# Expert tiles listed by batch class, and the attention of the first four batches woven into the last expert tiles

**Profile.** How to read it: one execution, slowest core, us unless ns; L and a number is a source line. 1 busy time by engine, 2 the same in 40 slices (tenths; PEclk the granted TensorE clock), 3 DMA queues, 4 the chain that set the end, 5 groups by cost and what they waited for, 6 DMA issues and landing times.

```text
span 397.5 us, 8573 instructions
## 1 busy us (share of the span) xinstructions
PE 334.9 (84%) x2572; PEld 306.0 (77%) x2572; DVE 264.8 (67%) x834; ACT 211.2 (53%) x429; POOL 175.4 (44%) x235
## 2 busy tenths in 40 slices
PE   3898899966748999799813999999978999999991
PEld 1797788865538999699813978888768999999891
DVE  3567877857724567666666579987786576667641
ACT  2357556535513454255303988887346676677330
POOL 0022776644462458534346676653232222333300
PEclk9999999989987999899965799999999999999998
DMA  8970001111223515112133000000000000000000
GB/s 280 432 282 1 23 31 32 39 50 40 69 82 81 175 54 161 48 53 55 36 102 129 2 0 2 2 3 0 2 2 0 2 15 14 13 11 2 22 20 16
DMA packets 17033, 23.71 MB, mean 60 GB/s; under 512 B 3424, under 2 KB 14176, under 8 KB 16208
## 3 DMA queue, kind: packets, MB, share of 16 engines
q1 hardware_dynamic: 13712, 17.97, 13.7%
q0 software_dynamic: 2272, 4.69, 3.5%
q10 hardware_dynamic: 1008, 0.53, 0.5%
HBM read 17.45 MB, written 6.73 MB: 61 GB/s over the span
## 4 chain that ended last, share of the span: by engine, by line
PE 62%; DVE 10%; issue 7%; POOL 2%; another core or an unknown queue 2%; ACT 2%; DMA 1%; DVEq 0%; POOLq 0%; ACTq 0%; SPq 0%
PE ps L1709 8%; PE ps L1710 8%; PE ps L1358 8%; PE ps L1360 6%; PE ps L1359 6%; PE ps L1558 5%; PE ps L1656 3%; PE ps L1750 3%; PE ps L1547 3%; PE ps L1671 2%; PE ps L1441 1%; PE ps L1683 1%; PE ps L1523 1%; PE ps L1617 1%
## 5 line engine op out<-in xcount | busy, mean ns | idle before, releaser
L1709 PE MATMUL ps<-sb_w_hi,sb_fh_hi 128*128 128x256 f32 x256 | 63.6, 286 | 0.9 <-POOL sb_w_lo L565 0.9
L1710 PE MATMUL ps<-sb_w_lo,sb_fh_hi 128*128 128x256 f32 x256 | 62.7, 283 | 0.0
L1709 PEld LDWEIGHTS ps<-sb_w_hi,sb_fh_hi 128*128 128x128 f32 x256 | 49.0, 192 | 1.4 <-POOL sb_w_lo L565 1.1
L1710 PEld LDWEIGHTS ps<-sb_w_lo,sb_fh_hi 128*128 128x128 f32 x256 | 49.1, 192 | 0.0
L565 POOL TENSOR_TENSOR sb_w_lo<-sb_x_in,sb_w_hi 128x256 fp32r<-128x256 f32 x32 | 23.3, 756 | 40.4 <-DVE sb_w_hi L1332 40.4
L427 POOL DMA_INDIRECT routed<-sb_rows_of,sb_row x32 | 31.8, 993 | 17.9 <-issue 9.9
L1358 PE MATMUL ps<-sb_w_hi,sb_rT_hi 128*128 x78 | 29.7, 381 | 10.0 <-issue 4.5
L1558 PE MATMUL ps<-sb_w,sb_stage 128*128 x234 | 33.7, 281 | 1.7 <-issue 1.1
L509 POOL DMA_INDIRECT answers<-sb_stage x24 | 23.5, 978 | 25.3 <-ACT sb_stage L666 21.4
L1558 PEld LDWEIGHTS ps<-sb_w,sb_stage 128*128 128x128 f32 x234 | 29.8, 195 | 2.9 <-issue 2.6
L537 POOL TENSOR_TENSOR sb_w_lo<-sb_stage,sb_w_hi 128x512 fp32r<-128x512 f32 x16 | 20.7, 1293 | 24.5 <-DVE sb_w_hi L1213 24.4
(11 more groups left out here) (278 smaller groups left out, 1052.0 us busy)
## 6 DMA issues: line engine op xcount, KB each, us to landing
sb_stage<-in_w SPq DMA_DIRECT2D x2, 1408.0 KB, 13.1
sb_w<-answers SPq DMA_DIRECT2D x8, 256.0 KB, 4.7
sb_stage<-routed SPq DMA_DIRECT2D x24, 65.0 KB
sb_w<-in_w SPq DMA_DIRECT2D x1, 1536.0 KB, 17.7
sb_x_in<-in_x_tok SPq DMA_DIRECT2D x1, 1024.0 KB, 8.8
sb_x_in<-in_ff_h SPq DMA_DIRECT2D x1, 1024.0 KB
sb_xT_in<-in_ff_h SPq DMA_DIRECT2D x1, 1024.0 KB, 5.1
out<-sb_work SPq DMA_DIRECT2D x8, 128.0 KB, 1.8
```

The lines of the kernel that those rows point to most:

```text
L1709: mm(dst, w_hi, x_hi, start=start, stop=False)
L1710: last = mm(dst, w_hi, x_lo, start=False, stop=stop and exact)
```

**Timings so far.**

| | us |
|---|---|
| median of 3 executions | 399.62 |
| lowest, highest | 398.31, 404.52 |
| the profiled execution's own time | 399.42 |
| its span in the profile | 397.5 |
| PE busy | 334.9 (84%) |
| DVE busy | 264.8 (67%) |
| ACT busy | 211.2 (53%) |
| POOL busy | 175.4 (44%) |

**Reference program.**

```python
x = _layernorm(x + _L0_attn_ref(x, ...))
x = _layernorm(x + _L0_ffn_ref(x, gate_w, w1, w2, w3))      # experts
x = _layernorm(x + _L1_attn_ref(x, Wqkv, bqkv, Wout, bout, omega))
x = _layernorm(x + _L1_ffn_ref(x, ...))

def _L0_ffn_ref(x, gate_w, w1, w2, w3):        # x2d: 2048 x 128
    scores = softmax(x2d @ gate_w.T)           # 8 experts
    top_scores, sel = top_k(scores, 2)
    # each token goes, scaled by its score, to two experts:
    #   h = silu(xe @ w1[e]) * (xe @ w3[e]);  out = h @ w2[e]     (128 -> 352 -> 128)
    # the two answers of a token are added

def _L1_attn_ref(x, Wqkv, bqkv, Wout, bout, omega):   # 16 heads of 8, 32 features
    q, k, v = split(x @ Wqkv + bqkv)
    q_prime, k_prime = exp(q @ omega - |q|^2 / 2), exp(k @ omega - |k|^2 / 2)
    # sums run over the tokens of one batch
    out = (q_prime @ (k_prime^T v)) / (q_prime @ sum(k_prime) + 1e-6)
    return out @ Wout + bout
```

**Modification.**

- The 24 tiles that are listed last now run over 16 regions, two for each expert: first the rows of batches 0 to 3 that are left (at most 14 tiles, numbers 15 to 28), then the rest. The list needs more small VectorE operations (`first_shares`, `first_steps`, `share_rest`, `list_rest`). The number of tiles is the same.
- Each batch has a buffer of its own for its answers. The answers of batches 0 to 3 are loaded once tiles 15 to 28 are stored; those of batches 4 to 7 once all are. Four of the buffers lie over weights of the first layer.
- The first attention steps stand in each engine's stream between the calls of the expert tiles 36 to 42 (a call holds the transposes of one tile and the last products of an earlier one). The PSUM banks and two buffers of the attention are others for that.
- The check for low parts (`odd`) is cut into nine reductions, done while the expert tiles run, and its count is read by TensorE later.
- `bout` is split by GpSimd, one operation to a tile, and no longer by VectorE in one row. The second ternary matrix is split two tiles earlier.

```diff
@@ -23,7 +23,10 @@
 WIDE = D + 2
 AT_SCORE, AT_DEST = D, D + 1
 ANSWERS = TOKENS * TOP_K + (EXPERTS + DUMMY_TILES) * P
-RING, GOT_RING = 11, 6
+RING = 11
+EARLY_BATCHES = 4
+FIRST_TILES = TOKENS // BATCHES * EARLY_BATCHES * TOP_K // P + EXPERTS - 1 - FULL_AFTER[0][1]
+FIRST_END = AHEAD + FIRST_TILES
 REGION = TOKENS + P
 ROWS = EXPERTS * REGION + DUMMY_TILES * P
...
@@ -40,8 +43,7 @@
 AT_RANK = SEQ + 32
 AT_COUNT = AT_RANK + TILES * EXPERTS
 TABLE_STEPS = 16
-BOUT_AT = 25
-SPLIT_AT = (15, 17, 19, 21, 29, 31, 33, 35)
+SPLIT_AT = (15, 17, 19, 21, 27, 29, 31, 33)
 EXPERTS_AT = {0: (0, 1), 1: (2, 3, 4), 2: (5, 6, 7)}
...
@@ -241,7 +246,11 @@
         act1 = act1_room[:, 0:FLY * HIDDEN].rearrange("p (j f) -> p j f", j=FLY)
 
 
-        got = w2[:, :, :, :].rearrange("p e h d -> p (e h d)").rearrange("p (n t k d) -> p n t k d", t=TILES, k=TOP_K, d=D)
+        got_last = w2[:, :, :, :].rearrange("p e h d -> p (e h d)").rearrange("p (n t k d) -> p n t k d", t=TILES, k=TOP_K, d=D)
+
+        def got(b):
+            return got_first[:, b, :, :, :] if b < EARLY_BATCHES else got_last[:, b - EARLY_BATCHES, :, :, :]
+
         x_kept = rows_by_k[:, :, :, 0, 0:D]
         kvT = hT[:, 0, 1, :].rearrange("p (g c) -> p g c", c=2 * FEATS)
         sum1 = work[:, 0, 0:SEQ].rearrange("p (t d) -> p t d", d=D)
...
@@ -371,19 +380,31 @@
             sp.wait_ge(tb["ready"], PHASES)
             sp.wait_ge(sent_of[PHASES - 1], 16 * TILES * TOP_K * (BATCHES - PHASE_ENDS[-2]))
             sp.wait_ge(wt["zero_rows"], 16 * (EXPERTS + 1))
-            for t in range(AHEAD, SLOT_TILES, FLY):
+            by_token = answers[0:TOKENS * TOP_K, :].rearrange("(b t p k) d -> b p t (k d)", t=TILES, p=P, k=TOP_K)
+
+            def load_answers(b):
+                sp.dma_start(got(b).rearrange("p t k d -> p t (k d)"), by_token[b]).then_inc(at_got[b], 16)
+
+            for t in range(AHEAD, SLOT_TILES - FLY, FLY):
                 load_rows(t, FLY)
-                if t == AHEAD + 3 * FLY:
+                if t == AHEAD + 2 * FLY:
 
                     sp.wait_ge(mo["stored_ahead"], 16 * AHEAD)
                     sp.dma_start(ff_h[1], A["ff_h"][:, FF_TILES:, :]).then_inc(ld["ff_h1"], 16)
 
+            load_rows(SLOT_TILES - FLY, 1)
+            for j in range(FLY):
+                sp.wait_ge(mo_out[j], 16 * len(range(AHEAD + j, FIRST_END, FLY)))
+            load_answers(0)
+            load_rows(SLOT_TILES - 2, 1)
+            load_answers(1)
+            load_rows(SLOT_TILES - 1, 1)
+            load_answers(2)
+            load_answers(3)
             for j in range(FLY):
                 sp.wait_ge(mo_out[j], 16 * ((SLOT_TILES - AHEAD) // FLY))
-            by_token = answers[0:TOKENS * TOP_K, :].rearrange("(b t p k) d -> b p t (k d)", t=TILES, p=P, k=TOP_K)
-            for b in range(BATCHES):
-                wait(sp, at["sum1"], b - GOT_RING + 1)
-                sp.dma_start(got[:, b % GOT_RING, :, :, :].rearrange("p t k d -> p t (k d)"), by_token[b]).then_inc(at_got[b % GOT_RING], 16)
+            for b in range(EARLY_BATCHES, BATCHES):
+                load_answers(b)
 
 
...
@@ -491,6 +512,21 @@
                 nc.gpsimd.tensor_tensor(ff_out_w[:, :, :], ff_out[:, :, :],
                                         ff_out_s[:, :].unsqueeze(1).to_broadcast([P, FF_TILES, D]), ALU.mult).then_inc(wt["ff_out"], 1)
 
+            def split_bout(n):
+                less = [const[:, C_SPLIT + k:C_SPLIT + k + 1] for k in range(3)]
+                part, rest = b_part[:, 0:D], b_rest[:, 0:D]
...
@@ -501,27 +537,22 @@
                     split_ff_in(n % 2)
                 elif n == 6:
                     scaled_out()
-
-            for t in range(SLOT_TILES):
+                elif n < 14:
+                    split_bout(n - 7)
+
...
+                store_answers(t)
+                if t >= AHEAD - 1:
+                    prepare(t - AHEAD + 1)
+            def attention_first():
+                store_answers(31)
+                answers_sum(0)
+                store_answers(32)
+                answers_sum(1)
+                x2_root(0)
+                store_answers(33)
+                store_answers(34)
+                x2_root(1)
+                low_x2(0)
+                store_answers(35)
+                answers_sum(2)
+                pool.wait_ge(wt["ff_lo"], 2 * FF_TILES)
+                pool.memset(v_rooms[:, 0, :, :, FEATS:], 1.0).then_inc(at["ones"], 1)
+                pool.memset(v_rooms[:, 1, :, :, FEATS:], 1.0).then_inc(at["ones"], 1)
+                store_answers(36)
+                low_parts(0, 0)
+                store_answers(37)
+                low_x2(1)
+                store_answers(38)
+                low_parts(0, 1)
+                x2_root(2)
+                answers_sum(3)
+                low_parts(1, 0)
+                low_x2(2)
+                x2_root(3)
+                answers_sum(4)
+
+            attention_first()
+            attention(attention_step, first=5, end=ATTENTION_STEPS + 2)
             mlp_rest(0)
             mlp_rest(1)
...
@@ -778,7 +846,19 @@
             def mlp_step(i):
                 mlp_first(i)
                 mlp_rest(i)
-            attention(attention_step)
+            expert_step(39)
+            turned_x2(0)
+            expert_step(40)
+            biased_and_squared(0, 0)
+            expert_step(41)
+            turned_x2(1)
+            expert_step(42)
+            biased_and_squared(0, 1)
+            key_exps(0)
+            biased_and_squared(1, 0)
+            query_exps(0)
+            turned_x2(2)
+            attention(attention_step, first=5)
             high_x3(5)
             mlp_first(0)
...
+                dve.wait_ge(tb["step"], at + 7)
+                V.tensor_scalar(region_step[:, :], region_step[:, :], float(P), float(REGION), ALU.mult, ALU.add).then_inc(tb["step"], 1)
+
+            def first_shares():
+
+                dve.wait_ge(tb["rest"], 1)
+                V.tensor_scalar(need[:, :], need_i[:, :], P.bit_length() - 1, None, ALU.logical_shift_right).then_inc(tb["rest"], 1)
+                dve.wait_ge(tb["step"], TABLE_STEPS * (PHASES - 1))
+                dve.wait_ge(tb["rest"], 2)
+                V.tensor_tensor(first_share[:, :], need[:, :], taken[:, 0:EXPERTS], ALU.subtract).then_inc(tb["rest"], 1)
+                dve.wait_ge(tb["rest"], 3)
+                V.tensor_scalar(first_share[:, :], first_share[:, :], 0.0, None, ALU.max).then_inc(tb["rest"], 1)
+                dve.wait_ge(tb["rest"], 4)
+                V.tensor_tensor(taken[:, EXPERTS:2 * EXPERTS], taken[:, 0:EXPERTS], first_share[:, :], ALU.add).then_inc(tb["rest"], 1)
+
+            def first_steps():
+
+                dve.wait_ge(tb["rest"], 5)
+                V.tensor_tensor(upto_p[:, :, :], tri, first_share[:, :].unsqueeze(1).to_broadcast([P, EXPERTS, EXPERTS]), ALU.mult).then_inc(tb["rest"], 1)
+                V.tensor_tensor(step_2[:, :], taken[:, 1:], taken[:, 0:2 * EXPERTS], ALU.subtract).then_inc(tb["rest"], 1)
+                dve.wait_ge(tb["rest"], 6)
+                V.reduce_sum(upto_2[:, 1:EXPERTS + 1], upto_p[:, :, :], axis=AX.X).then_inc(tb["rest"], 1)
+                dve.wait_ge(tb["rest"], 7)
+                V.tensor_tensor(step_2[:, 0:EXPERTS], step_2[:, 0:EXPERTS], first_share[:, :], ALU.subtract).then_inc(tb["rest"], 1)
+                dve.wait_ge(tb["rest"], 9)
+                V.scalar_tensor_tensor(step_2[:, :], step_2[:, :], float(P), region_2[:, :], ALU.mult, ALU.add).then_inc(tb["rest"], 1)
+
+            def share_rest():
+
+                at = TABLE_STEPS * (PHASES - 1)
+                dve.wait_ge(tb["step"], at + 1)
+                V.tensor_scalar(n_tiles[:, :], n_tiles_i[:, :], P.bit_length() - 1, None, ALU.logical_shift_right).then_inc(tb["step"], 1)
+                dve.wait_ge(tb["rest"], 10)
+                dve.wait_ge(tb["step"], at + 2)
+                V.tensor_tensor(share[:, :], n_tiles[:, :], taken[:, EXPERTS:2 * EXPERTS], ALU.subtract).then_inc(tb["step"], 1)
+                dve.wait_ge(tb["step"], at + 3)
+                V.tensor_tensor(upto_p[:, :, :], tri, share[:, :].unsqueeze(1).to_broadcast([P, EXPERTS, EXPERTS]), ALU.mult).then_inc(tb["step"], 1)
+                V.scalar_tensor_tensor(step_2[:, EXPERTS:], share[:, :], -float(P), step_2[:, EXPERTS:], ALU.mult, ALU.add).then_inc(tb["step"], 1)
+                dve.wait_ge(tb["step"], at + 4)
+                V.reduce_sum(upto_2[:, EXPERTS + 1:], upto_p[:, :, :], axis=AX.X).then_inc(tb["step"], 1)
+                dve.wait_ge(tb["step"], at + 6)
+                V.tensor_scalar(upto_2[:, EXPERTS + 1:], upto_2[:, EXPERTS + 1:], upto_2[:, EXPERTS:EXPERTS + 1], None, ALU.add).then_inc(tb["step"], 1)
+
+            def list_rest():
+
+                at, n, regions = TABLE_STEPS * (PHASES - 1) + 7, PHASE_TILES[-1], 2 * EXPERTS
+                mine = slice(PHASE_FIRST[-1], PHASE_FIRST[-1] + n)
+                dve.wait_ge(g0["tr"], BATCHES)
```

(163 more changed lines are left out.)

139 lines of the change are left out of this document (81 added, 58 removed).

**Effect.** The edit saved 3.1% of the run time.

The changed kernel took 385.85 us in the median (384.94 to 387.89, 4 runs) beside 399.31 us for the kernel before: a ratio of 0.9692, 95% interval 0.9651 to 0.9733, or 3.1% faster. Measured again later, beside the kernel before on the same chip, the ratio was 0.9695 (0.9645 to 0.9745). The forecast was 386 us.

What follows compares the result with a forecast made beforehand. A chain of latencies fills the 20 us seam after the expert tiles, leaving TensorE mostly idle. 399.6 - 14 (seam) - 3 (bout) + 3.5 (costs) = 386 us, 8 times in 10 between 379 and 394.

Steps and rivals of the forecast that it cites:

- The key features about 14 us earlier: Seam between expert tiles and attention: batch 0's key features start near 204 us rather than at 218.85, about 14 us gained.
- 3 us for the woven TensorE work: Transposes, keys and values put ahead of batch 0's key features on TensorE: about 3 us at full clock.
- bout frees 3 us of VectorE: Expert tiles wait while VectorE splits bout, 160.83 to 164.64 us; one GpSimd operation per tile frees 3 us.
- 3 us of cost for nine reductions, the longer list and stalls: Reductions among expert tiles, longer tile list in the third phase, stalls where woven attention steps are not ready: 3 us lost.
- 0.5 us for gaps behind the last tile: After the last expert tile: gaps between the latency-bound attention steps, 0.5 us lost.
- The way to the other side: Woven steps wait for batch 0's answers, stalling the last ten tiles; no seam gain, 7.4 us more: about 408 us; slower 0.03.

**Why the prediction was right, and where its terms missed.**

The kernel is faster because the chain from the stored answers to the first key features (loads, sum, norm, transposes, keys, their split) no longer runs while TensorE stands still. The start of the last expert product and that of the first key features were 18.9 us apart before and are 2.1 us apart now. Taking the overlap back, with all else of the change kept, brought the time to 398.16 us, ratio 0.9971 to the kernel before; with it the ratio is 0.9695. So (0.9971 - 0.9695) x 399 = 11 of the 12 to 13 us are overlap (each ratio is to the kernel before on the same chip). It comes in three steps, each measured as a kernel of its own:

| kernel | seam us | median us | ratio to before |
|---|---|---|---|
| before | 18.9 | 399.0 | 1 |
| change, no overlap, loads late | 18.6 | 398.16 | 0.9971 |
| and loads of batches 0 to 3 early | 14.5 | 393.04 | 0.9858 |
| and sums and norms beside the last tiles | 9.2 | 389.57 | 0.9786 |
| the change | 2.1 | 385.91 | 0.9695 |

The seam is the time from the start of the last expert product to the start of the first key features in the trace. The intervals of neighbouring steps overlap (0.9926 to 1.0015, 0.9761 to 0.9954, 0.9734 to 0.9838, 0.9645 to 0.9745), so the size of a single step is known only to within a few us from the medians; the seams in the traces fall in the same order. Only the last step needs attention work in TensorE's own stream, and it is worth 3.7 us of the 12. By the code, the list by batch class is what makes all three possible (it was not tried without), since in the old list the answers of batches 0 to 3 are complete only with the last tile.

Now the terms of the forecast, which was 399.6 - 14 - 3 + 3.5 = 386 us. For their sizes distances within a trace are used, as they don't move with what happened ahead of them (the clock within them still counts). There is one trace of each kernel in the table. The columns are: store of tile 15 to store of tile 30; store of tile 30 to first key features; first key features (batch 0) to those of batch 3; key features of batch 7 to the first product of the feed-forward part's second layer.

| kernel | tiles 15 to 30 | tile 30 to key features | batches 0 to 3 | start of feed-forward |
|---|---|---|---|---|
| before | 38.3 | 33.0 | 24.7 | 19.7 |
| before, bout on GpSimd | 34.4 | 32.8 | 25.2 | 19.7 |
| change, no overlap, loads late | 35.3 | 32.9 | 26.7 | 20.9 |
| sums and norms woven | 35.4 | 23.5 | 27.7 | 20.9 |
| the change | 35.2 | 18.7 | 28.2 | 20.9 |

1. **The key features about 14 us earlier.** The second column fell from 33.0 to 18.7 us: 14.3 us. The forecast's 3 us for the woven TensorE work ahead of them was about right too: tile 30's store to the last product took 16.6 us instead of 14.1.

2. **bout frees 3 us of VectorE.** With that part alone, tiles 15 to 30 took 3.9 us less and the median was 2.9 us lower (ratio 0.9928, 0.9887 to 0.9970). Right, and slightly small. The row on VectorE took 3.7 us, and 1.3 us of that was one multiplication that ran long beside a GpSimd operation; more on it at the end.

3. **3 us of cost for nine reductions, the longer list and stalls.** Mis-sized. Between tiles 15 and 30 the other parts of the change cost 35.2 - 34.4 = 0.8 us. The longer list showed no cost: from the store of tile 0 to that of tile 15 it took 34.4 us before and 34.6 us after. The variants with the longer list show 32.8 to 35.5 us there, so a cost of about 1 us would not be seen. What the reductions cost by themselves was not measured; VectorE was busy for 6.5 to 8.6 of each 10 us from 150 to 190 us in the changed kernel.

4. **0.5 us for gaps behind the last tile.** This step failed; it measured 3.5 us (24.7 to 28.2; 27.9 in a second profile of the changed kernel). The excess stands in the first two batches: the key features of batches 0 to 3 followed each other after 8.2, 8.1 and 8.4 us in the kernel before, and after 10.7, 9.1 and 8.4 us in the changed one. 2.0 us of the 3.5 also appear without any overlap, so they belong to the new sequence of the first attention steps; the other 1.5 us come with overlap. The forecast's picture of key features with everything else close behind was too kind: TensorE waited 1.83 us for the low part of the queries, a GpSimd operation behind two others, and then its clock was at the lower level. The twelve products of batch 0's query features started within 2.51 us (204.43 to 206.94; 1.84 us in the second profile, where the clock fell only after six of them), the same twelve of batch 1 within 1.42 us (215.39 to 216.81). In return the twelve of batch 0's key features, 2.52 us in the kernel before (218.85 to 221.37), took 1.42 us (199.79 to 201.21). Moving the last store out of the way of that low part gave 385.60 against 385.91 us, a difference smaller than either kernel's spread (384 to 388 us), so what the place in GpSimd's queue costs stays open.

5. **A term that the forecast lacked.** The start of the feed-forward part costs 1.2 us, the same in every kernel that has the change's order there (20.9 against 19.7 us). The attention's output moved to the PSUM bank 3, which the first layer's third product also uses, so the order was changed to two products, then the attention's rows, then the third. The change's timeline shows two waits of TensorE there that the kernel before did not have (1.41 us together; a later wait is 0.24 us shorter, which makes the 1.2):

```profile
272.71 0.23 PE L1873 MATMUL ps<-sb_bout,sb_ones_bf 128*128 128x128 bf16 x1 [0.74 <-DVE sb_work L1413]
...
274.44 0.38 PE L1902 MATMUL ps<-sb_w_hi,sb_front_hi 128*128 128x256 f32 x1 [0.67 <-DVE sb_stage L1420]
```

That the bank is the reason is read from the code and these waits; it was not tried by itself.

The measured terms give -14.3 - 3.9 + 0.8 + 3.5 + 1.2 = -12.7 us, beside medians that differ by 13.5 and 13.2 us in the two measurements (12.2 us by the ratio 0.9695). (For the kernel without overlap the same columns add up to +0.1 us, where its median lay 1.2 us lower; medians of these kernels are not known better than that.) The forecast sum was -13.5. So the total was hit partly by luck: 3 us were allowed for costs among the tiles, of which 0.8 came, and 0.5 us behind them, where 4.7 came. The 2.0 us more of cost in all stand against 1.2 us more of gain from the first two terms.

6. **The way to the other side**, that the woven steps wait for batch 0's answers and stall the tiles: it did not happen at that size. The first answers were loaded at 178.58 us and summed at 184.49, and the transposes that need them stood at 191.06. The distance of ten tiles that the list leaves between tile 28 and the last one was enough for the answers. A small form of it is there: at 194.53 us TensorE had waited 1.23 us for the low part of batch 0's normalized rows, with the last expert product still to come.

**What to carry to other kernels.**

Between two stages of one core, first draw the chain from the last store of the one to the first full-rate product of the other, and then ask which part of the first stage's output it really needs: sorting the work so that this part is done ten tiles early was worth 11 of the 12 us here, and early loads with sums and norms on the other engines gave 7 of them (ratio 0.9971 to 0.9786) before a single step was moved in TensorE's stream. Count the ramp behind the seam as a term of its own: here it gave back 3.5 us plus 1.2 us at the next stage's start. A row of small dependent operations on one in-order engine (3.7 us for seven) can be spread over the iterations of an engine that has gaps; here that was worth 2.9 us.

**What the runs showed of the hardware that was not expected.**

- A seam leaves TensorE slow behind it. In the kernel before, it was busy for 1.12 of the 10 us from 200 to 210, and from 210 to 220 the granted clock was 0.50, its lower level (1.2 GHz). With sums and norms woven but TensorE's steps behind the last tile, TensorE waited 3.19 us until 199.88, and in the next 10 us it was busy for 7.88 us and the clock was 0.50:

```profile
200.00:210.00 10.00, 7.88 (x32) 7.05 (x33) 3.77 (x12) 7.98 (x15) 5.80 (x9) 0.50 0.33 106
```

  Busy time is itself longer at the lower clock: the 16 products of the key sums took 1.90 us in the change, and 3.52 us in the trace of the kernel with the last store one place later, at the lower level. The Trainium skill, TensorE: Matmul & The Clock Gate, section "What's actually happening", says that there are just these two levels and that the lower one is that of an idle array. The traces agree in that it came behind waits: in the changed kernel the products ahead of the wait of 1.83 us started every 0.12 us, those behind it every 0.21 us. With the last store one place later it came a little later, at 206.4 us, 1.1 us into the products that followed a wait of 1.75 us.

- A VectorE operation can run several times as long beside one of GpSimd. Two multiplications of the same form in the kernel before, from its split of `bout`, and the GpSimd operation beside the first:

```profile
161.08 1.69 DVE L861 TENSOR_SCALAR sb_work<-sb_bout,sb_const 128x128 f32<-128x128 bf16 x1
161.57 1.10 POOL L491 TENSOR_TENSOR sb_ff_out_w<-sb_stage,sb_ff_out_s 128x512 f32<-128x512 f32 x1
163.46 0.42 DVE L867 TENSOR_SCALAR sb_work<-sb_bout,sb_const 128x128 f32<-128x128 bf16 x1
```

  The first took 1.27 us longer and ended at 162.77, 0.1 us behind GpSimd's. At 274.46 us a normalizing operation took 1.25 us that took 0.34 us at 259.90, and it ended 0.15 us behind a GpSimd operation. What makes it so was not tried.

- The switch of ScalarE to the exponential stands behind the seam:

```profile
200.91 1.28 ACT L783 ACT_TABLE_LOAD   x1
202.21 1.02 ACT L783 ACTIVATE sb_stage<-ps 128x1024 f32<-128x1024 f32 x1
```

  It cost 202.21 - 200.91 = 1.30 us. The Trainium skill, ScalarE: Activation LUTs, section "What ACT_TABLE_LOAD costs", states about 1.28 us for the load and 1.38 us for a drain with it, 2.66 us in all. The load agrees; the second part does not show here, and the measured 1.30 us decides.

- In both profiles of the changed kernel TensorE kept the full clock through its first products, and the fourth group of three products came at 14.7 us. In the kernel before and in all five variants it came at 16.0 to 16.4 us: there the clock was at the lower level from the first product on, or fell to it within about 1 us. The second product, before and after:

```profile
12.03 0.63 PE L1359 MATMUL ps<-sb_front_lo,sb_xT_hi 128*128 128x512 f32 x1
```

```profile
11.72 0.39 PE L1540 MATMUL ps<-sb_front_lo,sb_xT_hi 128*128 128x512 f32 x1
```

  Four of the five variants have the changed kernel's first part, so that part does not explain it; why stays open, and so does whether the other executions of the changed kernel have it too. It shifts whole profiles by 1.6 us (the spans differ by 397.5 - 383.1 = 14.4 us, the medians by 13.5), which is why the terms above were taken as distances within a trace.
